# Film stage of a decoder kernel: feed-forward addition, outer norm and final norm of a group done one group later

## The chip, the cores and the metric

The kernel runs on all 8 cores of one Trainium2 chip, as one launch. The metric is device microseconds of the slowest core. Engines: PE is TensorE (matmuls; PEld its weight loads), DVE is VectorE, ACT is ScalarE, POOL is GpSimd, SP issues DMAs.

## The reference

A decoder of four layers on x of 32 batches x 128 tokens x 128 features, float32. The change lies in the tail of the first layer's cross attention, a block with a long convolution, a modulation ("film") and a feed-forward network. With `y` the convolved signal and `fo` the modulation (128 + 128 columns per token), that tail computes for each token:

```
y    = y * fo[:, :128] + (fo[:, 128:] + x)            # modulate
n    = layernorm(y) * g_ffn + b_ffn
h    = gelu(n @ W1 + b1)                              # 128 -> 512
y    = y + b2 + h @ W2                                # 512 -> 128, add_ffn
r    = (layernorm(y)) * g_norm_out + (x + b_norm_out) # outer
x    = layernorm(r)                                   # normed
```

## The kernel before

Every core runs the same program on its own order of the 32 batches; the cores exchange nothing in this stage. The program is a list of twelve stages, one after another, each closed by a barrier of all engines (`Scope.close`, L41 to L64). The stage that is touched is `film_ffn` (L3475); it comes after the convolution (`s4d_convolve`) and before the first expert stage. In the profile its work runs from 611.4 us (first `modulate`) to 749.2 us (last `normed`).

The 32 batches are cut in 8 groups of 4 (`GR`, `GROUPS`). `Y`, `FO` and `X` hold all batches in SBUF and are updated in place, so no transfer belongs to a group. The order on each engine is written out by hand, with semaphores in between, and each engine works its own list in order. For group g:

- **DVE** (L3654 to L3662). `modulate(g)` multiplies and adds (L3616, L3619), then `statistics` (L3606, L3609, L3611) gives mean and variance for the inner norm. `add_ffn(g)` (L3623) waits for the second matmul's result, adds it to the residual (L3627), and takes statistics. `outer(g)` (L3631) is eight scalar_tensor_tensor instructions on 128x128 (four at L3636, four at L3642) and statistics. `normed(g)` (L3648) is four instructions that write `X`. In iteration i of its loop, DVE does modulate(i), normed(i-3), outer(i-2), add_ffn(i-1).
- **POOL** (L3518 to L3536). Per iteration i: the residual addition on 128x512 (L3521) for group i; `power` (L3516), a 128x4 power to -1/2, for the outer norm of group i-2 and for the final norm of group i-3; then `power` for the inner norm of group i, which waits for modulate(i), the shift (L3530, L3532), and two additions on 128x512 (L3535, L3536).
- **ACT** (L3577 to L3593). For group g: four normalizations to `xn` (L3584), which wait for the shift of group g; a copy of the transposed tile (L3587); four gelus (L3593), one behind each up projection.
- **PE** (L3557 to L3571). For group g: four transposes (L3562), then `down(g-1)`, the second matmul of the group before (L3554, 16 matmuls), then the four up projections of group g (L3570). `down(7)` comes last. `py` has two buffers in PSUM, `ph` one.

A semaphore that closes a ring: PE's `down(i-1)` stands behind the transposes of group i, and in DVE's list `modulate(i+1)` stands behind `add_ffn(i-1)`:

```
                if 0 <= i - 2 < GROUPS:
                    outer(i - 2)
                if 0 <= i - 1 < GROUPS:
                    add_ffn(i - 1)
```

Of the kernel before, what the change touches and what calls it, by code (L numbers as in the profile page):

```python
# [3474 lines left out]
def film_ffn(core):  # L3475
# [4 lines left out]
    GROUPS = B // GR  # L3480
# [24 lines left out]
    def of(buffer, g):  # L3505
        return buffer[:, g * GR:(g + 1) * GR, :]

    with nc.Block() as block:
        @block.gpsimd
        def _(pool):  # L3510
            given.wait(pool)
            wide_b2, wide_bo = (v[:].unsqueeze(1).to_broadcast([T, GR, D]) for v in (b2, bo))

            def power(k, g):
                pool.wait_ge(var_eps[k], g + 1)
                return pool.tensor_tensor(rs[k][:, g, :], ve[k][:, g, :], core.neghalf[:, 0:GR], ALU.pow).then_inc(rstd[k], 1)  # L3516

            for i in range(GROUPS + 3):  # L3518
                if i < GROUPS:

                    pool.tensor_tensor(of(FO, i)[:, :, D:2 * D], of(FO, i)[:, :, D:2 * D], of(X, i), ALU.add).then_inc(R.residual, 1)  # L3521
                if 0 <= i - 2 < GROUPS:
                    power(1, i - 2)
                if 0 <= i - 3 < GROUPS:
                    power(2, i - 3)
                if i < GROUPS:
                    power(0, i)

                    pool.wait_ge(rstd[0], i + 1)
                    pool.tensor_tensor(shift[:, i, :].unsqueeze(2), mv[0][:, i, :, 0:1], rs[0][:, i, :].unsqueeze(2), ALU.mult).then_inc(R.shift_ready, 1)  # L3530
                    pool.wait_ge(R.shift_ready, 2 * i + 1)
                    pool.tensor_scalar(shift[:, i, :], shift[:, i, :], -1.0, None, ALU.mult).then_inc(R.shift_ready, 1)  # L3532

                    pool.wait_ge(R.xt_ready, i + 1)
                    pool.tensor_tensor(of(FO, i)[:, :, 0:D], of(Y, i), wide_b2, ALU.add).then_inc(R.xtb_ready, 1)  # L3535
                    pool.tensor_tensor(of(FO, i)[:, :, D:2 * D], of(X, i), wide_bo, ALU.add).then_inc(R.xb_ready, 1)  # L3536
# [58 lines left out]
        @block.vector  # L3595
        def _(dve):
            given.wait(dve)

            dve.wait_ge(R.bias_psum, 1)
            dve.tensor_tensor(b1[:], b1[:], py[0][:, 0, 0:FC], ALU.add).then_inc(R.scaled_w, 1)  # L3600
            dve.wait_ge(R.scaled_w, 1)
            dve.tensor_scalar(w1[:], w1[:], gf[:, 0:1], None, ALU.mult).then_inc(R.weights_ready, 1)

            def statistics(k, src, g):
                for b in range(GR):
                    dve.bn_stats(st[k][:, g, b, :], src[:, b, :]).then_inc(stats[k], 1)  # L3606
                dve.wait_ge(stats[k], GR * (g + 1))
                for b in range(GR):
                    dve.bn_aggr(mv[k][:, g, b, :], st[k][:, g, b, :]).then_inc(mean_var[k], 1)  # L3609
                dve.wait_ge(mean_var[k], GR * (g + 1))  # L3610
                dve.tensor_scalar(ve[k][:, g, :].unsqueeze(2), mv[k][:, g, :, 1:2], LN_EPS, None, ALU.add).then_inc(var_eps[k], 1)  # L3611

            def modulate(g):

                y = of(Y, g)
                dve.tensor_tensor(y, y, of(FO, g)[:, :, 0:D], ALU.mult).then_inc(R.modulated, 1)  # L3616
                dve.wait_ge(R.modulated, g + 1)
                dve.wait_ge(R.residual, g + 1)
                dve.tensor_tensor(y, y, of(FO, g)[:, :, D:2 * D], ALU.add).then_inc(R.xt_ready, 1)  # L3619
                dve.wait_ge(R.xt_ready, g + 1)  # L3620
                statistics(0, y, g)

            def add_ffn(g):  # L3623
                dve.wait_ge(R.y_psum, g + 1)
                dve.wait_ge(R.xtb_ready, g + 1)
                dve.wait_ge(R.xn_ready, GR * (g + 1))
                dve.tensor_tensor(of(Y, g), py[g % 2][:], of(FO, g)[:, :, 0:D], ALU.add).then_inc(R.xt2_ready, 1)  # L3627
                dve.wait_ge(R.xt2_ready, g + 1)
                statistics(1, of(Y, g), g)

            def outer(g):  # L3631

                if g >= 2:
                    dve.wait_ge(R.done, GR * (g - 1))
                for b in range(GR):
                    dve.scalar_tensor_tensor(out=rm[g % 2][:, b, :], in0=Y[:, g * GR + b, :], scalar=mv[1][:, g, b, 0:1], in1=go[:],  # L3636
                                             op0=ALU.subtract, op1=ALU.mult).then_inc(R.scaled, 1)
                dve.wait_ge(R.scaled, GR * (g + 1))
                dve.wait_ge(rstd[1], g + 1)
                dve.wait_ge(R.xb_ready, g + 1)  # L3640
                for b in range(GR):
                    last = dve.scalar_tensor_tensor(out=rm[g % 2][:, b, :], in0=rm[g % 2][:, b, :], scalar=rs[1][:, g, b:b + 1],  # L3642
                                                    in1=of(FO, g)[:, b, D:2 * D], op0=ALU.mult, op1=ALU.add)
                last.then_inc(R.sum_ready, 1)
                dve.wait_ge(R.sum_ready, g + 1)
                statistics(2, rm[g % 2], g)

            def normed(g):  # L3648
                dve.wait_ge(rstd[2], g + 1)
                for b in range(GR):  # L3650
                    dve.tensor_scalar(X[:, g * GR + b, :], rm[g % 2][:, b, :], mv[2][:, g, b, 0:1], rs[2][:, g, b:b + 1],
                                      ALU.subtract, ALU.mult).then_inc(R.done, 1)

            for i in range(GROUPS + 3):  # L3654
                if i < GROUPS:
                    modulate(i)
                if 0 <= i - 3 < GROUPS:
                    normed(i - 3)
                if 0 <= i - 2 < GROUPS:
                    outer(i - 2)  # L3660
                if 0 <= i - 1 < GROUPS:
                    add_ffn(i - 1)  # L3662
            dve.wait_ge(R.done, B)
    s.close(given)

# [129 lines left out]
```

## Time and profile before

| what | value |
|---|---|
| median of 3 runs | 2068.04 us |
| the runs | 2080.35, 2062.58, 2068.04 us |
| the profiled execution, its own time | 2072.51 us |
| its span on the slowest core (core 5) | 2070.8 us |
| spans of the other cores | 2013.7 to 2061.3 us |
| film stage on core 5 | 611.4 to 749.2 us, 137.8 us |

The time of an execution is that of its slowest core and stands 1.7 us above the span, from the first to the last instruction. Times in the trace count from the start of that span. A view called timeline merges equal instructions of one engine that follow each other into one line: start, length, and how many.

### The profile page before, as it was taken

The numbers are of one execution on the slowest core, as the hardware profiler recorded it, in microseconds if no ns is written. First come the engines' busy times: TensorE is split into PE (matmuls) and PEld (weight loads), VectorE is DVE, ScalarE is ACT, GpSimd is POOL, SyncE is SP. The second block draws the span as 40 slices with busy tenths as digits, with TensorE's granted clock in tenths as the row PEclk, the third lists the DMA queues.
The fourth block names the chain that finished last, engine by engine and source line by source line (L and its number), as shares of the span: only waits on it lengthen the run. The fifth ranks groups of instructions, "written<-read, shape, count | busy, mean of one in ns | idle before, by whom it ended". The sixth has DMA issues, their size and how long they took to land. (4 is left out here: it accounts for less than half of the span.)

```text
span 2070.8 us, 36406 instructions; the slowest of 8 cores (2013.7 to 2070.8 us)
## 1 busy us (share of the span) xinstructions
PE 1451.7 (70%) x12492; PEld 1142.6 (55%) x12492; DVE 1269.7 (61%) x4529; ACT 791.4 (38%) x2205; POOL 766.9 (37%) x1084
## 2 busy tenths in 40 slices
PE   5989965777766664964639988844944665678668
PEld 4777754555544453942327766644933554556446
DVE  2568778999935744859954666654827544343432
ACT  2545544555533311632324444432711052322332
POOL 1689864766644513532320221224550100110300
PEclk9999975777767766978757899856967786877779
DMA  3000003210040041320003000076320002003000
GB/s 85 2 2 2 3 4 87 68 27 8 5 116 1 1 41 30 53 59 8 13 3 107 8 7 8 4 77 77 75 66 6 1 10 93 11 13 100 1 1 6
DMA packets 90390, 66.67 MB, mean 32 GB/s; under 512 B 28360, under 2 KB 84160, under 8 KB 89952
## 3 DMA queue, kind: packets, MB, share of 16 engines
q1 hardware_dynamic: 82160, 51.57, 11.7%
q0 software_dynamic: 5168, 11.91, 3.0%
q8 instruction: 102, 1.67, 0.3%
q10 hardware_dynamic: 2880, 0.86, 0.2%
q14 instruction: 80, 0.66, 0.1%
HBM read 52.49 MB, written 11.83 MB: 31 GB/s over the span
## 5 line engine op out<-in xcount | busy, mean ns | idle before, releaser
L3232 DVE MATCH_REPLACE8 topk_W<-topk_m,topk_W 128x120 f32<-128x120 f32 x384 | 98.3, 267 | 0.0
L1326 DVE TENSOR_REDUCE L0self_mpad<-L0self_bank 128x8 f32<-128x1024 f32 x64 | 75.4, 1219 | 28.6 <-PE L0self_bank L1155 28.6
L452 POOL TENSOR_TENSOR L1x_ss<-L1x_ss,neghalf 128x2 f32<-128x2 f32 x32 | 22.6, 707 | 177.3 <-DVE L1x_ss L834 177.3
L1263 ACT ACTIVATE L0self_PT<-L0self_bank 128x1024 f32<-128x1024 f32 x64 | 65.5, 1024 | 44.5 <-PE L0self_bank L1170 44.5
L3226 DVE MAX8 topk_m<-topk_W 128x8 f32<-128x120 f32 x384 | 79.7, 269 | 0.0
L505 PE MATMUL L1x_bank<-L1x_q,L1x_k 32*120 32x128 f32 x1024 | 79.4, 301 | 0.0
L1170 PE MATMUL L0self_bank<-L0self_mT,L0self_sel 32*128 32x128 f32 x1024 | 77.9, 292 | 0.8 <-DVE L0self_mT L1341 0.4
L1170 PEld LDWEIGHTS L0self_bank<-L0self_mT,L0self_sel 32*128 32x128 f32 x1024 | 65.3, 194 | 14.1 <-ACT L0self_mT L1276 6.9
L505 PEld LDWEIGHTS L1x_bank<-L1x_q,L1x_k 32*120 32x120 f32 x1024 | 66.4, 196 | 11.0 <-issue 3.7
L689 ACT ACTIVATE L1x_PT<-L1x_bank 120x1024 f32<-120x1024 f32 x64 | 62.2, 1025 | 8.2 <-PE L1x_bank L505 8.2
L2037 POOL DMA_INDIRECT L0ffn_xb<-L0ffn_rows,L0ffn_source x39 | 38.7, 991 | 68.4 <-DVE L0ffn_source L2324 41.7
L2037 POOL DMA_INDIRECT L1ffn_xb<-L1ffn_rows,L1ffn_source x39 | 38.1, 977 | 64.2 <-issue 44.3
L3197 ACT ACTIVATE topk_chosen_ex<-topk_m,topk_nmx 128x32 f32<-128x32 f32 x128 | 39.5, 309 | 50.3 <-DVE topk_m L3226 50.3
L895 DVE COPY L1x_k<-L1x_bank 128x480 f32<-128x480 f32 x32 | 21.1, 658 | 60.4 <-PE L1x_bank L596 60.4
L3066 POOL TENSOR_TENSOR topk_film<-topk_film,topk_bf 128x256 f32<-128x256 f32 x32 | 34.0, 1063 | 63.2 <-ACT topk_film L3163 63.2
L2195 ACT ACTIVATE L0ffn_hT<-L0ffn_ph,L0ffn_b1c 128x128 f32<-128x128 f32 x156 | 44.7, 370 | 32.9 <-PE L0ffn_ph L2130 19.3
L705 ACT ACTIVATE L1x_oT<-L1x_bank 128x128 f32<-128x128 f32 x32 | 8.9, 278 | 123.0 <-PE L1x_bank L533 123.0
L3117 PE MATMUL topk_bank<-topk_aT,topk_V 120*128 120x128 f32 x64 | 22.4, 447 | 45.6 <-ACT topk_aT L3167 45.6
L3516 POOL TENSOR_TENSOR filmffn_rs<-filmffn_ve,neghalf 128x4 f32<-128x4 f32 x24 | 26.9, 1130 | 72.8 <-DVE filmffn_ve L3611 72.8
L3131 PE MATMUL topk_bank<-topk_wf,topk_cT 128*128 128x512 f32 x64 | 52.8, 923 | 1.1 <-ACT topk_cT L3173 1.1
L2195 ACT ACTIVATE L1ffn_hT<-L1ffn_ph,L1ffn_b1c 128x128 f32<-128x128 f32 x156 | 44.6, 370 | 22.6 <-PE L1ffn_ph L2130 12.6
L3109 PE MATMUL topk_bank<-topk_diag,topk_P 128*120 128x128 f32 x256 | 44.8, 329 | 10.5 <-POOL topk_diag L3085 10.5
(854 smaller groups left out, 4836.7 us busy)
## 6 DMA issues: line engine op xcount, KB each, us to landing
toeplitz<-s4d_kernel SPq DMA_DIRECT2D x8, 1024.0 KB, 5.7
L2experts_table<-in_L_experts SPq DMA_DIRECT2D x8, 514.5 KB, 9.2
L3experts_table<-in_L_experts SPq DMA_DIRECT2D x8, 514.5 KB, 10.7
L0ffn_W<-in_L_experts_w SPq DMA_DIRECT2D x1, 4096.0 KB
L1ffn_W<-in_L_experts_w SPq DMA_DIRECT2D x1, 4096.0 KB
L0ffn_finished<-L0ffn_z SPq DMA_DIRECT2D x9, 256.0 KB
L1ffn_finished<-L1ffn_z SPq DMA_DIRECT2D x9, 256.0 KB
L0ffn_rows<-X SPq DMA_DIRECT2D x1, 2048.0 KB, 23.0
```

What stands on the lines that cost most here:

```text
L505: last = pe.matmul(scores[0:K, j, c * T:(c + 1) * T], k4[rows, c, :], q4[rows, c, :], start=True, stop=True)
L689: act.activation(PTs[p][:, own], scores[0:K, own].rearrange("k j (c t) -> k j c t", t=T), ACT.Exp, scale=scale).then_inc(pT_ready[half], 1)
L1170: last = pe.matmul(scores[:, j, c * T:(c + 1) * T], sel[rows(j), c, :], mT[half][rows(j), :], start=False, stop=True, skip_group_check=True)
L1263: act.activation(PTs[n % 2][:, own], scores[:, own, :].rearrange("k j (c t) -> k j c t", t=T), ACT.Exp, scale=-scale).then_inc(P_ready[hal ...
L1326: dve.tensor_reduce(mpad[half][:, own, 0:4], scores[:, own, :].rearrange("t j (c k) -> t j c k", k=T), AX.X, ALU.max).then_inc(max_ready[h ...
L2037: pool.indirect_dma_start(xb[:, k, :], None, rows, bass.IndirectOffsetOnAxis(ap=source[:, k:k + 1], axis=0)).then_inc(x_in[k % XS], 16)
L2195: act.activation(hT[k % 2][:, side], ph[k % 2][:, side], ACT.Gelu if first else ACT.Relu, bias=b1c[:, f, k:k + 1]).then_inc(R.h_ready, 1)
L3109: last = pe.matmul(aT_ps, P[d % 2][:, h, :], diag[:, h, :], start=h == 0, stop=h == H - 1)
L3131: pe.matmul(film_ps, cT[:], wf[:], start=True, stop=True).then_inc(R.film_psum, 1)
L3197: act.activation(chosen_ex[:, h], m8[n % 2][:, :, h, :], ACT.Exp, bias=nmx[n % 2][:, h:h + 1], scale=scale, accum_out=sm[n % 2][:, h:h + 1 ...
L3226: dve.max(m8[n % 2][:, q, h, :], W[:, h, :] if q else scores[:, h, :]).then_inc(R.sorted_, 1)
L3232: dve.match_replace(W[:, h, :], m8[n % 2][:, q, h, :], W[:, h, :] if q else scores[:, h, :], TAKEN).then_inc(R.taken, 1)
```

## The change

Groups are numbered the same, and no instruction is added, removed or changed in shape. On DVE add_ffn, outer and normed are each done one iteration later, and both loops, DVE's and POOL's, have one iteration more. On POOL the two powers that belong to the outer and the final norm are done one iteration later too. The power of the inner norm, and everything on PE and ACT, stays where it is.

```diff
--- before.py
+++ after.py
@@ -3515,14 +3515,14 @@
                 pool.wait_ge(var_eps[k], g + 1)
                 return pool.tensor_tensor(rs[k][:, g, :], ve[k][:, g, :], core.neghalf[:, 0:GR], ALU.pow).then_inc(rstd[k], 1)
 
-            for i in range(GROUPS + 3):
+            for i in range(GROUPS + 4):
                 if i < GROUPS:
 
                     pool.tensor_tensor(of(FO, i)[:, :, D:2 * D], of(FO, i)[:, :, D:2 * D], of(X, i), ALU.add).then_inc(R.residual, 1)
-                if 0 <= i - 2 < GROUPS:
-                    power(1, i - 2)
                 if 0 <= i - 3 < GROUPS:
-                    power(2, i - 3)
+                    power(1, i - 3)
+                if 0 <= i - 4 < GROUPS:
+                    power(2, i - 4)
                 if i < GROUPS:
                     power(0, i)
 
@@ -3651,15 +3651,15 @@
                     dve.tensor_scalar(X[:, g * GR + b, :], rm[g % 2][:, b, :], mv[2][:, g, b, 0:1], rs[2][:, g, b:b + 1],
                                       ALU.subtract, ALU.mult).then_inc(R.done, 1)
 
-            for i in range(GROUPS + 3):
+            for i in range(GROUPS + 4):
                 if i < GROUPS:
                     modulate(i)
+                if 0 <= i - 4 < GROUPS:
+                    normed(i - 4)
                 if 0 <= i - 3 < GROUPS:
-                    normed(i - 3)
+                    outer(i - 3)
                 if 0 <= i - 2 < GROUPS:
-                    outer(i - 2)
-                if 0 <= i - 1 < GROUPS:
-                    add_ffn(i - 1)
+                    add_ffn(i - 2)
             dve.wait_ge(R.done, B)
     s.close(given)
```

## Rows read from the trace of the kernel before

**Rows 1.** The page of the profile, its first line.

```profile
span 2070.8 us, 36406 instructions; the slowest of 8 cores (2013.7 to 2070.8 us)
```

**Rows 2.** Waits in 611 to 750 us: total, times, longest.

```profile
DVE Y L3627 <- PE filmffn_py L3554: 36.3, 7, 12.1
ACT filmffn_xn L3584 <- POOL filmffn_shift L3532: 31.0, 7, 10.7
```

**Rows 3.** Timeline, DVE, one lap: start, length, [idle before, releaser].

```profile
665.28 0.69 DVE L3627 TENSOR_TENSOR Y<-filmffn_py,FO 128x512 f32<-128x512 f32 x1 [3.26 <-PE filmffn_py L3554]
...
667.40 0.68 DVE L3616 TENSOR_TENSOR Y<-Y,FO 128x512 f32<-128x512 f32 x1
...
670.24 1.10 DVE L3651 TENSOR_SCALAR X<-filmffn_rm,filmffn_mv,filmffn_rs 128x128 f32<-128x128 f32 x4
...
672.43 3.16 DVE L3642 SCALAR_TENSOR_TENSOR filmffn_rm<-filmffn_rm,filmffn_rs,FO 128x128 f32<-128x128 f32 x4
...
676.95 0.17 DVE L3611 TENSOR_SCALAR filmffn_ve<-filmffn_mv 128x4 f32<-128x4 f32 x1
681.32 0.69 DVE L3627 TENSOR_TENSOR Y<-filmffn_py,FO 128x512 f32<-128x512 f32 x1 [4.20 <-PE filmffn_py L3554]
```

**Rows 4.** Timeline, POOL, the same lap.

```profile
667.57 2.39 POOL L3516 TENSOR_TENSOR filmffn_rs<-filmffn_ve,neghalf 128x4 f32<-128x4 f32 x2 [5.95 <-DVE filmffn_ve L3611]
670.41 1.03 POOL L3516 TENSOR_TENSOR filmffn_rs<-filmffn_ve,neghalf 128x4 f32<-128x4 f32 x1 [0.46 <-DVE filmffn_ve L3611]
...
672.54 0.33 POOL L3532 TENSOR_SCALAR filmffn_shift<-filmffn_shift 128x4 f32<-128x4 f32 x1
...
675.41 1.31 POOL L3521 TENSOR_TENSOR FO<-FO,X 128x512 f32<-128x512 f32 x1
```

**Rows 5.** Timeline, ACT, groups 1 and 7.

```profile
626.92 1.64 ACT L3584 ACTIVATE filmffn_xn<-Y,filmffn_shift,filmffn_rs 128x128 f32<-128x128 f32 x4
...
637.91 0.69 ACT L3593 ACTIVATE filmffn_hT<-filmffn_ph,filmffn_b 128x512 f32<-128x512 f32 x1 [0.17 <-PE filmffn_ph L3570]
...
719.79 1.65 ACT L3584 ACTIVATE filmffn_xn<-Y,filmffn_shift,filmffn_rs 128x128 f32<-128x128 f32 x4 [3.50 <-POOL filmffn_shift L3532]
```

**Rows 6.** Timeline, PE, first and last groups.

```profile
620.13 6.17 PE L3570 MATMUL filmffn_ph<-filmffn_xT,filmffn_w 128*128 128x512 f32 x8 [0.78 <-ACT filmffn_xT L3587]
628.61 1.12 PE L3562 MATMUL filmffn_tp<-ident,filmffn_xn 128*128 128x128 f32 x4 [2.31 <-ACT filmffn_xn L3584]
629.52 4.91 PE L3554 MATMUL filmffn_py<-filmffn_w,filmffn_hT 128*128 128x128 f32 x32
634.27 3.60 PE L3570 MATMUL filmffn_ph<-filmffn_xT,filmffn_w 128*128 128x512 f32 x8
...
643.97 6.16 PE L3554 MATMUL filmffn_py<-filmffn_w,filmffn_hT 128*128 128x128 f32 x32
...
732.81 3.84 PE L3554 MATMUL filmffn_py<-filmffn_w,filmffn_hT 128*128 128x128 f32 x32 [0.78 <-ACT filmffn_hT L3593]
```

**Rows 7.** Timeline, POOL and DVE, start of the stage.

```profile
626.52 1.26 POOL L3521 TENSOR_TENSOR FO<-FO,X 128x512 f32<-128x512 f32 x1
...
634.47 0.69 DVE L3627 TENSOR_TENSOR Y<-filmffn_py,FO 128x512 f32<-128x512 f32 x1 [12.06 <-PE filmffn_py L3554]
...
644.11 1.03 DVE L3611 TENSOR_SCALAR filmffn_ve<-filmffn_mv 128x4 f32<-128x4 f32 x1
```

**Rows 8.** Timeline, DVE, end of the stage.

```profile
728.63 0.69 DVE L3627 TENSOR_TENSOR Y<-filmffn_py,FO 128x512 f32<-128x512 f32 x1 [4.63 <-PE filmffn_py L3554]
...
732.98 1.11 DVE L3651 TENSOR_SCALAR X<-filmffn_rm,filmffn_mv,filmffn_rs 128x128 f32<-128x128 f32 x4 [2.13 <-POOL filmffn_rs L3516]
...
737.79 0.69 DVE L3627 TENSOR_TENSOR Y<-filmffn_py,FO 128x512 f32<-128x512 f32 x1
...
748.09 1.11 DVE L3651 TENSOR_SCALAR X<-filmffn_rm,filmffn_mv,filmffn_rs 128x128 f32<-128x128 f32 x4 [1.12 <-POOL filmffn_rs L3516]
```

**Rows 9.** Windows, engines, then PEclk, DMA share, GB/s.

```profile
640.00:655.00 15.00, 10.50 (x44) 8.24 (x44) 9.62 (x36) 5.00 (x9) 7.32 (x8) 0.77 0.00 1
```

## The prediction

> **What bounds the kernel now.** The first line of the page says what is timed: the slowest core spans 2070.8 us, the others down to 2013.7 [rows 1]. The film stage is 137.8 us of it on that core. A window in the middle of the stage shows no engine full (PE 10.5 us of 15, DVE 9.6, POOL 7.3, ACT 5.0) and no transfers, a DMA share of 0.00 [rows 9]. Such a stretch is bound by a ring of waits, and the view of waits names two sides of it: DVE sits 36.3 us before add_ffn for PE's second matmul, and ACT sits 31.0 us before the inner normalization for POOL's shift [rows 2].
>
> The timeline shows the ring. The addition of group 2 starts at 665.28, that of group 3 at 681.32: one lap is 16.04 us. Within it DVE does add_ffn, modulate (from 667.40), normed (670.24), outer and statistics, up to 677.12, which is 11.84 us of work without a gap, and then waits 4.20 us for PE [rows 3]. PE's part of the lap (transposes, down, up) can't start earlier, since the shift it needs comes out of modulate, and modulate stands in DVE's list behind the add_ffn that waits for the down batch one place ahead. From the ACT rows, the normalization of group 1 starts at 626.92 and that of group 7 at 719.79 [rows 5]: 92.87 us for six laps, 15.48 us each.
>
> **What the change does to the ring.** No instruction, DMA or queue entry is added; SP has nothing here. DVE's modulate(i+1) now stands behind add_ffn(i-1) of a down batch that is a whole lap old. So the shift is ready a lap earlier, and what ends last is either the ring of PE and ACT alone or DVE's own work. I price both.
>
> Ring of PE and ACT, from the one lap in which the shift was ready in time, that of group 1. Normalizations start at 626.92 [rows 5], transposes at 628.61 (1.69 later), down at 629.52 (0.91), up at 634.27 (4.75) [rows 6], last gelu from 637.91 to 638.60 (4.33) [rows 5]. The next normalization is released there: 1.69 + 0.91 + 4.75 + 4.33 = 11.68, less the 0.10 by which 626.92 itself overlaps the gelu before it (I take 11.6). Its one soft term is the down batch, whose length follows the clock: 3.84 us at the best (the last batch), 6.16 at the worst [rows 6]. That makes the lap 10.7 to 13.0 us. I take 4.75, since it was measured behind an idle gap of 2.31 us before the transposes, and the new lap leaves the same gap (the 4.33 of gelus end 0.73 after up, plus 1.69).
>
> DVE's own lap: 11.84 us, the measured run of its work [rows 3]. It contains collisions: the four instructions of L3642 took 3.16 us beside POOL's wide additions. Near the end, where POOL is idle, normed, outer and statistics go from 732.98 to 737.79, 4.81 us for what takes 6.88 from 670.24 to 677.12 [rows 3, 8]: 2.1 us of a lap are collisions, DVE's lap would be 9.8 us without them, and L3642 about 0.27 us for one of its four. POOL's chain is triggered by modulate's end (power at 670.41, wide additions from 672.87 to 676.72 [rows 4]), and DVE does the same instructions behind modulate as before, so the two meet in the same places; I keep 11.84. POOL itself is busy 9.1 us a lap (667.57 to 676.72) [rows 4], below both.
>
> The Trainium skill speaks to these collisions ("SBUF — State Buffer", section "Who interferes with whom"): a VectorE instruction with two SBUF inputs and a GpSimd instruction that reads SBUF exclude each other for a whole instruction, whichever starts first. The 3.16 us agree with it. By that rule the danger of this change is that DVE, now without idle time, has a third of POOL's wide additions in its way instead of two; its price is in the rivals, from rows.
>
> Start. POOL's residual addition for group 2 is done at 627.78 and the addition of group 0 doesn't start before 634.47, after 12.06 us of idle DVE [rows 7]: modulate(2), 2.84 us (667.40 to 670.24 [rows 3]), goes into that hole at no cost. Add_ffn(0) is then followed by modulate(3) and outer(0), where it was modulate(2) and outer(0): DVE is free at 645.14 as before [rows 7]. If the hole weren't there, 2.8 us would be lost once. PE: the normalization of group 2 is released by the last gelu at 638.5, since its shift is ready by then (modulate(2) is over at about 630, and a shift comes 2.6 us behind its modulate, 670.24 to 672.87 [rows 3, 4]). So down(1) ends at 638.5 + 1.69 + 0.91 + 4.75 = 645.9, and add_ffn(1) starts there.
>
> Middle. DVE: add_ffn(5) four laps later, 645.9 + 4 x 11.84 = 693.3. PE: down(5) ends at 645.9 + 4 x 11.6 = 692.3, down(6) at 703.9. DVE is just the later one at group 5.
>
> End. From 728.63 to 737.79 the last laps of before have no modulate, a wait of 2.13 us for POOL's powers, normed, outer and statistics: 9.16 us from one addition to the next [rows 8]. So DVE could start add_ffn(6) at 702.5, but down(6) ends at 703.9, and add_ffn(7) starts at 703.9 + 9.16 = 713.1. Down(7) is done by then: up(7) and its gelus end at 703.9 + 4.33 = 708.2, and the last batch took 3.84 us [rows 6]. Behind the last addition stands what stood there before, 749.20 - 737.79 = 11.41 us [rows 8]. The stage ends at 724.5 instead of 749.2: **24.7 us** saved. Put together: six laps of 11.6 for six of 15.48 is 23.3, and the rest is add_ffn(7), which came 18.0 us after the last normalization before and now comes about 16.7 after it.
>
> Nothing waits beside the stage for a fixed time: no transfer is under way in it [rows 9], and the barrier behind it passes the gain on. Against the profiled execution, 2072.5 (1.7 outside the span), it makes 2047.8; that execution stands 4.5 above the median of the runs, 2068.0, so I predict 2068.0 - 24.7 = **2043.3 us**, 1.2% less. A measurement of this kernel can tell about 1% (20.7 us) from no change.
>
> Bounds of the terms. Down batches all at 3.84: PE's lap falls to 10.7 and DVE binds throughout, add_ffn(1) at 645.1, add_ffn(5) at 692.5, two end laps of 9.16, 710.8, end 722.2: 27.0 saved. DVE free of collisions (9.8 a lap): PE binds, still 24.7. Down batches all at 6.16: first down at 647.3, laps of 13.0, down(6) at 712.3, add_ffn(7) behind down(7) at about 723, end 734.4: 14.8 saved.
>
> **Rivals.**
>
> A. The clock makes the down batches long. For it: batches of 6.16 us stand in the trace [rows 6]. Against: they follow idle gaps of 5 to 6 us on PE, which the change takes away. All at 6.16: 14.8 us saved, 2053.2.
>
> B. POOL takes a third collision out of DVE's lap, 1.3 us less the 0.27 that the instruction takes alone: 12.85 a lap, add_ffn(5) at 697.3, two end laps, 715.6, end 727.0: 22.2 saved, 2045.8. For it: L3521 ran at 675.41 beside statistics, with only 4 us of slack behind it that are gone now [rows 3, 4]. Against: it ends at 676.72, before the place of the next addition.
>
> C. The gain is given back behind the stage. Cores differ by up to 57.1 us at the end with the same program [rows 1], so later stages hold waits that depend on when a core arrives. All cores win the same here, which speaks against it. If half the gain goes: 12 us saved, 2056.
>
> D. Slower. PE stays at the low level of its clock (1.2 GHz) throughout the stage, since every burst still begins behind a gap of 2.3 us. Then up takes 6.17 as at 620.13 and down 6.16 [rows 6]: a lap of 1.69 + 0.91 + 6.16 + 6.17 + 0.73 = 15.7, six of them 94, against 92.87. After group 7's normalization: 2.6 + 6.16 + 6.17 + 0.7, down(7) 6.2, then 11.41, 33.2 against 29.4 before. Together 4.9 us slower, 2073. It decides from a mean granted clock below about 0.55 in the stage. Against: the window shows 0.77 with longer gaps [rows 9], and each up batch but the first took 3.60.
>
> E. It doesn't do what it says: some other wait (py's two buffers, `xb_ready`, POOL's list) ties modulate to the down batch still. 2068. Against: down(g) waits for add_ffn(g-2), which DVE reaches before the modulate(g+1) that the transposes ahead of down(g) need anyway.
>
> **How the numbers follow.** Forecast 0.62 (own range 2036 to 2050: 22 to 27 saved, and some 5 us of spread between runs); A 0.14, B 0.07, C 0.10, D 0.03, E 0.04. Range 2033 to 2060: it takes in A, B, C and leaves out D, E and the far ends. Faster by over 1% means below 2047.4: most of the forecast (0.54), most of B (0.05), a part of A and C (0.05), 0.64; within 1%, the rest of these and E and D, 0.33; slower by over 1%, 0.03.
>
> **What would show it.** Six laps between ACT's normalizations of group 1 and group 7 near 11.8 us; DVE's wait for the down batch from 36.3 us to under 10; ACT's wait for the shift from 31.0 to a few us; L3642 still 3.16 us a lap; PE idle before transposes 2.3 to 3 us; the end of the stage 24.7 us earlier. I am wrong if add_ffn still waits 3 us or more a lap, if L3642 or modulate grew by over 1 us a lap, or if the stage got its 25 us and the span did not.

## The result and the profile after

| kernel | median of the runs | ratio to before, 95% interval |
|---|---|---|
| before | 2072.48 us, 10 runs | |
| changed | 2053.55 us, 10 runs | 0.9877, 0.9840 to 0.9913 |

The medians take in all runs, the ratio leaves disturbed ones out. By the ratio the change saves 1.23%, 25.5 us of 2072.5, with an interval of 18 to 33 us. The medians are 18.9 us apart, 0.91%. The forecast was 2043.3 us; the median of the changed kernel is 10 us above it. Of that, 4.4 us are the median of before, which went from 2068.04 us over 3 runs to 2072.48 over 10. Two further series on other occasions gave 0.9818 (0.9746 to 0.9890) and 0.9871 (0.9817 to 0.9924).

The view of the cores (span, mean granted clock of TensorE) shows that the profiled execution has two kinds of core:

```profile
core 0: 2033.1 us, clock 0.798
...
core 4: 2046.1 us, clock 0.768
core 5: 2052.0 us, clock 0.760
```

Cores 0 to 3, 6 and 7 stand for the first kind: their film stage takes 109.7 to 111.0 us, from the first modulate to the last normed, where all eight cores took 136.5 to 139.6 before. Cores 4 and 5 take 119.4 and 119.1. The page shows the slowest core, 5; the ring is read on core 0 first. Timeline of DVE on core 0, the first addition, one lap and then the additions alone; it answers to [rows 3] and [rows 8]:

```profile
630.45 0.69 DVE L3627 TENSOR_TENSOR Y<-filmffn_py,FO 128x512 f32<-128x512 f32 x1 [4.48 <-PE filmffn_py L3554]
...
641.04 0.68 DVE L3627 TENSOR_TENSOR Y<-filmffn_py,FO 128x512 f32<-128x512 f32 x1
...
643.15 0.68 DVE L3616 TENSOR_TENSOR Y<-Y,FO 128x512 f32<-128x512 f32 x1
...
645.99 1.11 DVE L3651 TENSOR_SCALAR X<-filmffn_rm,filmffn_mv,filmffn_rs 128x128 f32<-128x128 f32 x4
...
648.18 3.17 DVE L3642 SCALAR_TENSOR_TENSOR filmffn_rm<-filmffn_rm,filmffn_rs,FO 128x128 f32<-128x128 f32 x4
...
652.71 0.17 DVE L3611 TENSOR_SCALAR filmffn_ve<-filmffn_mv 128x4 f32<-128x4 f32 x1
652.81 0.69 DVE L3627 TENSOR_TENSOR Y<-filmffn_py,FO 128x512 f32<-128x512 f32 x1
...
664.61 0.69 DVE L3627 TENSOR_TENSOR Y<-filmffn_py,FO 128x512 f32<-128x512 f32 x1
...
676.40 0.69 DVE L3627 TENSOR_TENSOR Y<-filmffn_py,FO 128x512 f32<-128x512 f32 x1
...
688.19 0.69 DVE L3627 TENSOR_TENSOR Y<-filmffn_py,FO 128x512 f32<-128x512 f32 x1
...
692.54 1.11 DVE L3651 TENSOR_SCALAR X<-filmffn_rm,filmffn_mv,filmffn_rs 128x128 f32<-128x128 f32 x4 [2.13 <-POOL filmffn_rs L3516]
...
697.35 0.69 DVE L3627 TENSOR_TENSOR Y<-filmffn_py,FO 128x512 f32<-128x512 f32 x1
...
706.47 0.69 DVE L3627 TENSOR_TENSOR Y<-filmffn_py,FO 128x512 f32<-128x512 f32 x1
...
716.77 1.11 DVE L3651 TENSOR_SCALAR X<-filmffn_rm,filmffn_mv,filmffn_rs 128x128 f32<-128x128 f32 x4 [1.12 <-POOL filmffn_rs L3516]
```

Behind the first addition the wait for PE in front of L3627 is gone: modulate, normed, outer and statistics follow each other, and the next addition starts at once. The first lap, without a normed, takes 10.59 us, the next four 11.77, 11.80, 11.79 and 11.79; then two end laps of 9.16 and 9.12, each with a wait of about 2.1 us for POOL's powers, and 11.4 us to the end. All of DVE's waits for the down batch are 4.5 us on this core, all in front of the first addition, against 36.3 us in [rows 2] (38.0 on core 0 itself). POOL on the same lap, for [rows 4]:

```profile
643.32 2.39 POOL L3516 TENSOR_TENSOR filmffn_rs<-filmffn_ve,neghalf 128x4 f32<-128x4 f32 x2 [2.22 <-DVE filmffn_ve L3611]
646.16 1.03 POOL L3516 TENSOR_TENSOR filmffn_rs<-filmffn_ve,neghalf 128x4 f32<-128x4 f32 x1 [0.45 <-DVE filmffn_ve L3611]
...
648.30 0.33 POOL L3532 TENSOR_SCALAR filmffn_shift<-filmffn_shift 128x4 f32<-128x4 f32 x1
648.59 1.33 POOL L3535 TENSOR_TENSOR FO<-Y,filmffn_b 128x512 f32<-128x512 f32 x1
...
651.16 1.32 POOL L3521 TENSOR_TENSOR FO<-FO,X 128x512 f32<-128x512 f32 x1
```

It starts its power and its wide additions as far behind modulate as before, and L3642 takes the same 3.17 us beside them. PE on core 0, for [rows 6], and two windows of it (engines' busy time, then PEclk, DMA share, GB/s):

```profile
646.14 0.66 PE L3562 MATMUL filmffn_tp<-ident,filmffn_xn 128*128 128x128 f32 x4 [2.31 <-ACT filmffn_xn L3584]
646.63 3.74 PE L3554 MATMUL filmffn_py<-filmffn_w,filmffn_hT 128*128 128x128 f32 x32
650.20 3.60 PE L3570 MATMUL filmffn_ph<-filmffn_xT,filmffn_w 128*128 128x512 f32 x8
656.12 0.66 PE L3562 MATMUL filmffn_tp<-ident,filmffn_xn 128*128 128x128 f32 x4 [2.31 <-ACT filmffn_xn L3584]
```

```profile
646.00:650.00 4.00, 3.86 (x35) 3.87 (x36) 3.96 (x12) 0.68 (x2) 3.67 (x5) 1.00 0.00 0
650.00:654.00 4.00, 3.80 (x12) 1.54 (x10) 3.86 (x15) 2.22 (x4) 2.49 (x2) 1.00 0.00 0
```

Transposes wait 2.31 us for the normalization, as ahead of group 1 before. But they are 0.49 us in front of the down batch instead of 0.91, and down stands 3.57 us in front of up, at a granted clock of 1.00 (2.4 GHz). PE's lap is 9.98 us, and 1.8 us of each DVE lap are PE's to spare. One lap on each such core is longer, 11.5 us: on core 0 a down batch behind the same gap of 2.31 us took 4.86 us, at a granted clock of 0.58 from 666 to 670 us, and DVE did not wait for it. On core 5 it is different:

```profile
669.66 0.75 PE L3562 MATMUL filmffn_tp<-ident,filmffn_xn 128*128 128x128 f32 x4 [2.32 <-ACT filmffn_xn L3584]
670.24 5.73 PE L3554 MATMUL filmffn_py<-filmffn_w,filmffn_hT 128*128 128x128 f32 x32
675.79 4.38 PE L3570 MATMUL filmffn_ph<-filmffn_xT,filmffn_w 128*128 128x512 f32 x8
682.49 0.75 PE L3562 MATMUL filmffn_tp<-ident,filmffn_xn 128*128 128x128 f32 x4 [2.32 <-ACT filmffn_xn L3584]
```

```profile
676.00:680.00 4.00, 4.00 (x8) 1.35 (x7) 3.83 (x15) 2.07 (x3) 1.70 (x2) 0.81 0.00 0
```

Up takes 4.38 us instead of 3.60, at a granted clock of 0.81. This lap is 12.83 us, and PE's others there are 11.5 or 12.8 (14.8 the first). PE is late in most of them, and DVE waits 12.3 us in all.

### The profile page after: what moved, and what is told of

Its sections match the earlier page's. It is cut to its first block and busy times, and to the rows that moved or that the text cites. A ratio compares the mean times of both kernels' runs of the same rounds, so it can differ in the third digit from the quotient of the medians.

```text
span 2052.0 us, 36406 instructions; the slowest of 8 cores (2016.0 to 2052.0 us)
## 1 busy us (share of the span) xinstructions
PE 1495.5 (73%) x12492; PEld 1176.7 (57%) x12492; DVE 1275.3 (62%) x4529; ACT 798.2 (39%) x2205; POOL 765.0 (37%) x1084
## 3 DMA queue, kind: packets, MB, share of 16 engines
q1 hardware_dynamic: 82160, 51.57, 15.2%
## 5 line engine op out<-in xcount | busy, mean ns | idle before, releaser
L1170 PE MATMUL L0self_bank<-L0self_mT,L0self_sel 32*128 32x128 f32 x1024 | 86.0, 314 | 0.8 <-DVE L0self_mT L1341 0.4
L1170 PEld LDWEIGHTS L0self_bank<-L0self_mT,L0self_sel 32*128 32x128 f32 x1024 | 72.3, 214 | 16.0 <-DVE L0self_mT L1341 7.6
L2140 PE MATMUL L0ffn_py<-L0ffn_ws,L0ffn_hT 128*128 128x128 f32 x312 | 50.4, 313 | 0.8 <-ACT L0ffn_hT L2195 0.8
```

The lines of the kernel that those rows point to most:

```text
L1170: last = pe.matmul(scores[:, j, c * T:(c + 1) * T], sel[rows(j), c, :], mT[half][rows(j), :], start=False, stop=True, skip_group_check=True)
L2140: last = pe.matmul(py[k % 2][:, 0:D], hT[k % 2][:, f * 128:(f + 1) * 128], ws[k % WL][:, F + f * D:F + (f + 1) * D], start=False, stop=f = ...
```

## The experiments

All stage times are from the first modulate to the last normed on a core, and the ones in this table are of the cores with up batches of 3.60 us, the usual kind. Laps are from one L3627 to the next, up to the end laps. "None formed" means that too few executions were left for a ratio. Diffs are cut to the lines that matter, with conditions left out.

| kernel | ratio to before | stage, us | laps, us |
|---|---|---|---|
| before | | 136.5 to 138.1 | 14.2 to 16.5 |
| changed, three times | 0.9877, 0.9818, 0.9871 | 109.6 to 111.0 | first 10.6 to 12.0, then 11.8 |
| relock | 0.9918 (0.9886 to 0.9949) | 121.8 to 127.4 | 11.8 to 17.9 |
| after_nobo | none formed | 106.6 to 109.4 | first 10.0 to 11.5, then 11.8, last 10.8 |
| outer_first | 0.9820 (0.9748 to 0.9892) | 100.8 to 102.4 | first 10.6 to 12.1, then 10.6 to 11.6 |
| before_half | 0.9964 (0.9893 to 1.0034) | 122.1 to 123.7 | 13.1 to 13.9 |
| after_half | 0.9864 (0.9796 to 0.9932) | 109.6 to 109.7 | first 11.1 to 13.8, then 11.8 |
| three_late | 0.9938 (0.9869 to 1.0007) | 115.1 | first 13.8, then 11.8 |
| late_eps | none formed | 101.7 to 102.3 | 10.0, 10.6 |
| after_early_xn | 0.9862 (0.9798 to 0.9926) | 109.8 to 112.7 | first 10.6, then 11.8 |
| eps_early_xn | 0.9869 (0.9811 to 0.9927) | 97.7 to 99.3 | 9.5, 10.6 |

**The changed kernel again** (after_again, after_second), no edit.

> The changed kernel again, as the yardstick for the three others on this chip. Theory: some 25 us below the kernel before (ratio 0.984 to 0.991). On a core whose PE runs at granted clock 1.00 the additions L3627 follow each other every 11.8 us with no wait for PE, and PE's lap is about 10.0 us; DVE binds.

> The changed kernel once more, beside the two others: stage 110.7 us on cores at granted clock 1.00, the kernel 25 us below the kernel before (ratio 0.982 to 0.991).

The stages are as expected: 110.6 to 110.8 us on all eight cores of the first, 109.6 to 110.8 in the second. The ratio of the second, 0.9871, lies in the expected span; that of the first, 0.9818 (0.9746 to 0.9890), just below it.

**relock** puts the old condition back, by one wait and without the old order:

```diff
 def modulate(g):
     y = of(Y, g)
+    if g >= 2:
+        dve.wait_ge(R.y_psum, g - 1)
     dve.tensor_tensor(y, y, of(FO, g)[:, :, 0:D], ALU.mult)
```

> The changed kernel with one wait more: modulate(g) waits for down(g-2), as it did in the kernel before through DVE's order. Nothing else differs. Theory (the ring through modulate was the bound): the wait gives back most of the gain, except the 2.1 us of add_ffn and statistics that no longer stand between the down batch and modulate. A lap of about 15.5 - 2.1 = 13.4 us, the stage some 124 us, 12 to 15 us slower than the changed kernel, so about 10 to 13 us below the kernel before. Rival (the gain comes from the new order alone, or from DVE's idle time being filled by other work): the same time as the changed kernel within 4 us.

The median of the stage over the cores is 124.2 us, as expected. The kernel is 0.8% below before, 17 us of 2088 with an interval of 11 to 24, a little more than the 10 to 13 expected; the changed kernel is 1.8% below in the same series (1.2% and 1.3% in the others). On core 1, modulate of DVE (here L3618) waits for the down batch and comes 13.1 us after the one before, and ACT's normalizations are as far apart:

```profile
681.91 0.69 DVE L3618 TENSOR_TENSOR Y<-Y,FO 128x512 f32<-128x512 f32 x1 [1.21 <-PE filmffn_py L3554]
...
691.59 0.69 DVE L3629 TENSOR_TENSOR Y<-filmffn_py,FO 128x512 f32<-128x512 f32 x1
...
695.04 0.69 DVE L3618 TENSOR_TENSOR Y<-Y,FO 128x512 f32<-128x512 f32 x1 [1.24 <-PE filmffn_py L3554]
```

```profile
687.44 1.65 ACT L3584 ACTIVATE filmffn_xn<-Y,filmffn_shift,filmffn_rs 128x128 f32<-128x128 f32 x4 [1.40 <-POOL filmffn_shift L3532]
...
700.55 1.65 ACT L3584 ACTIVATE filmffn_xn<-Y,filmffn_shift,filmffn_rs 128x128 f32<-128x128 f32 x4 [1.39 <-POOL filmffn_shift L3532]
```

So one wait, with nothing else changed, gives back half of the stage's gain: 124.2 us stands between 110.7 and 137. That half is shown. The other half no run isolates. The lap of 13.1 us against 15.5 fits what I expected of it, that add_ffn and its statistics, 2.1 us a lap, no longer stand between the down batch and modulate.

**before_half, after_half** cut the down batch in both kernels; they leave out half of the second product:

```diff
-for f in range(FC):
-    last = pe.matmul(py[g % 2][:, b, :], hT..., w2[:, f, :], start=f == 0, stop=f == FC - 1)
+for f in range(FC // 2):
+    last = pe.matmul(py[g % 2][:, b, :], hT..., w2[:, f, :], start=f == 0, stop=f == FC // 2 - 1)
```

> The kernel before with only 2 of the 4 accumulation steps of the down batch (8 matmuls instead of 16 a group): it leaves out half of the second feed-forward product. Theory (the down batch stands on the ring of before): every lap loses half of its down batch of 3.8 to 6.2 us, so 2 to 3 us each, the stage falls from 137.5 by 14 to 20 us, and DVE's wait before L3627 shrinks by as much. Rival (the batch is beside the path): stage unchanged within 2 us.

> The changed kernel with the same cut: it leaves out half of the second feed-forward product. Theory (on cores at granted clock 1.00 DVE's own lap of 11.8 us binds and PE has 1.8 us to spare): PE's lap falls from 10.0 to about 8.1 us, the stage stays at 110.7 us within 2 us. Rival (PE's ring still binds): 10 us or more off the stage.

Both as expected in the stage. The same cut takes 14 us off that of before (13 to 17 core by core) and 1 us off that of the changed kernel, whose laps stay at 11.8 us. That is DVE binding, shown by taking PE's work away. (In the whole kernel before_half shows 0.4%, not clear of no change.) The 14 us are the low end of what I expected, since the halved batch of before still takes 3.62 us, nearly what the whole one took at its best, 3.84 [rows 6]. PE on core 0 of before_half:

```profile
648.04 3.62 PE L3554 MATMUL filmffn_py<-filmffn_w,filmffn_hT 128*128 128x128 f32 x16
651.45 4.01 PE L3570 MATMUL filmffn_ph<-filmffn_xT,filmffn_w 128*128 128x512 f32 x8
661.03 1.11 PE L3562 MATMUL filmffn_tp<-ident,filmffn_xn 128*128 128x128 f32 x4 [5.57 <-ACT filmffn_xn L3584]
```

**three_late** does everything of add_ffn, outer, normed and their powers one more group later (GROUPS + 5).

> The changed kernel with add_ffn, outer, normed and their powers another group later (GROUPS + 5). Theory (one group of slack takes modulate off the ring, more buys nothing; DVE has 11.8 us of work a lap either way): the stage within 3 us of the 110.7 of the changed kernel; one end lap with a wait of 2.1 us for the powers more, one hole before the first addition (4.5 us) less. Rival (the down batch still holds DVE somewhere in the changed kernel): 5 us or more faster.

4.4 us slower, outside the 3 us I allowed. The laps are 11.8 us as expected. The start costs more: modulate(3) now also stands ahead of the first addition and waits 5.3 us for POOL's residual addition, and the first addition comes 27.1 us into the stage instead of 23.3. That is 3.8 of the 4.4 us. The rest is in the laps: a third end lap of 9.1 us takes the place of a middle one, but the first lap is 13.8 us instead of 10.6. One group of distance was enough, and a second is paid for, at the start above all.

**after_nobo** takes one of POOL's three wide additions away; it leaves out the addition of b_norm_out:

```diff
-pool.tensor_tensor(of(FO, i)[:, :, D:2 * D], of(X, i), wide_bo, ALU.add).then_inc(R.xb_ready, 1)
...
-dve.wait_ge(R.xb_ready, g + 1)
...
-in1=of(FO, g)[:, b, D:2 * D]
+in1=X[:, g * GR + b, :]
```

> The changed kernel without POOL's addition of b_norm_out (L3536) and without its wait; outer reads X directly. It leaves out the addition of b_norm_out. Theory (DVE's lap of 11.8 us with two collisions binds now): one collision of about 1.0 us a lap goes, the lap falls to about 10.8, the stage is 5 to 7 us shorter than in the changed kernel on cores whose PE is at granted clock 1.00, and less (0 to 2 us) on cores at 0.81, where PE binds. Rival (PE and ACT bind everywhere): no change of the stage, below 1 us.

A miss: 1.5 us, not 5 to 7. L3642 (here L3640) still takes 3.16 us. DVE, then POOL, on core 5:

```profile
665.98 3.16 DVE L3640 SCALAR_TENSOR_TENSOR filmffn_rm<-filmffn_rm,filmffn_rs,X 128x128 f32<-128x128 f32 x4
...
670.60 0.69 DVE L3626 TENSOR_TENSOR Y<-filmffn_py,FO 128x512 f32<-128x512 f32 x1
```

```profile
666.38 1.33 POOL L3535 TENSOR_TENSOR FO<-Y,filmffn_b 128x512 f32<-128x512 f32 x1
667.68 1.31 POOL L3521 TENSOR_TENSOR FO<-FO,X 128x512 f32<-128x512 f32 x1
```

POOL's additions follow one another, so the residual addition moved into the place of the one removed, and L3640 still meets two. The third addition of the changed kernel fell beside the statistics, which lost nothing by it, so taking one of three away freed nothing. The last lap before the end laps, where no residual addition is left and one addition stands alone, fell to 10.8 us. The first lap fell too, from 10.6 to 10.0, and DVE then waited longer for PE (6.9 us in all on core 0 instead of 4.5). So what counts is how many additions DVE's two-input instructions meet, not how many there are. That the middle laps are DVE's and not PE's was right; that one addition less is one collision less was wrong.

**outer_first** changes the order of DVE's list:

```diff
 modulate(i)
-normed(i - 4)
 outer(i - 3)
 add_ffn(i - 2)
+normed(i - 4)
```

> The changed kernel with DVE's order modulate(i), outer(i-3), add_ffn(i-2), normed(i-4), so that the two-input instructions of outer come before POOL's wide additions and not beside them. Theory: L3642 falls from 3.17 to about 1.14 us a lap; statistics' last instruction or normed may meet a wide addition instead (0.5 to 1 us). DVE's lap 10 to 11 us, PE's 10.0: the stage 5 to 9 us shorter on cores at granted clock 1.00, 0 to 3 us on cores at 0.81; the kernel 4 to 8 us faster than the changed one. Rival (the collisions move with the POOL chain and cost the same in another place): lap 11.8, no gain.

The size came as expected in the stage, 8.5 us off, the reason only in part. The kernel was to be 4 to 8 us faster than the changed one; the ratios of the same series, 0.9820 and 0.9818, show no difference, and with intervals of 0.7% each way they could not show one of that size. Collisions in part moved (core 5):

```profile
661.03 2.15 DVE L3642 SCALAR_TENSOR_TENSOR filmffn_rm<-filmffn_rm,filmffn_rs,FO 128x128 f32<-128x128 f32 x4
...
664.53 1.02 DVE L3611 TENSOR_SCALAR filmffn_ve<-filmffn_mv 128x4 f32<-128x4 f32 x1
665.47 0.68 DVE L3627 TENSOR_TENSOR Y<-filmffn_py,FO 128x512 f32<-128x512 f32 x1
```

L3642 fell to 2.15 us, but L3611 at 664.53 takes 1.02 instead of 0.17; middle laps are 10.6 and 11.6 us, and all laps ahead of the end laps together give 2.6 us. The larger part, 5.9 us, comes from the first end lap on; an end lap takes 7.05 instead of 9.16 us:

```profile
687.83 0.69 DVE L3627 TENSOR_TENSOR Y<-filmffn_py,FO 128x512 f32<-128x512 f32 x1
...
689.96 1.11 DVE L3651 TENSOR_SCALAR X<-filmffn_rm,filmffn_mv,filmffn_rs 128x128 f32<-128x128 f32 x4
...
694.88 0.69 DVE L3627 TENSOR_TENSOR Y<-filmffn_py,FO 128x512 f32<-128x512 f32 x1
```

Normed(i-4) now comes behind add_ffn, when its powers are long done, and the wait of 2.1 us per end lap, three times in the changed kernel, is gone.

**late_eps** is outer_first with the last step of outer's statistics moved behind add_ffn:

```diff
-statistics(2, rm[g % 2], g)
+statistics(2, rm[g % 2], g, last=False)
...
 add_ffn(i - 2)
+finish(2, i - 3)
 normed(i - 4)
```

> The kernel with outer ahead of add_ffn (stage 102.0 us, laps of 11.59 us), and the last step of outer's statistics (L3611, one input plus a scalar, 1.02 us there beside POOL's wide addition, 0.17 alone) done after add_ffn. Theory (POOL's wide additions cost DVE only where one of its instructions that shares with POOL starts during them): L3611's collision of 0.85 us a lap goes, laps of 10.6 to 10.8 us in the middle, the stage 3 to 5 us shorter, 97 to 99 us, the kernel 3 to 5 us faster than with outer first. Rival (the collision moves to the next instruction): laps stay at 11.6.

Laps of 10.6 us as expected, but no shorter stage: the waits for PE came back (core 0).

```profile
669.93 0.66 DVE L3631 TENSOR_TENSOR Y<-filmffn_py,FO 128x512 f32<-128x512 f32 x1
...
680.52 0.66 DVE L3631 TENSOR_TENSOR Y<-filmffn_py,FO 128x512 f32<-128x512 f32 x1
...
690.17 0.69 DVE L3631 TENSOR_TENSOR Y<-filmffn_py,FO 128x512 f32<-128x512 f32 x1 [2.71 <-PE filmffn_py L3554]
...
698.22 0.69 DVE L3631 TENSOR_TENSOR Y<-filmffn_py,FO 128x512 f32<-128x512 f32 x1 [1.06 <-PE filmffn_py L3554]
```

DVE waits 8.7 us in all for down batches: 3.8 in the last two rows, 4.3 in front of the first addition and 0.7 in front of the next two. With DVE at 10.6 us and PE's ring at 9.97 the two are so close that PE is late at both ends.

**after_early_xn, eps_early_xn** take the 2.31 us gap out of PE's ring, in the changed kernel and in late_eps:

```diff
+normalize(0)
 for g in range(GROUPS):
-    normalize(g)
     act.activation(xT[g % 2][:], tp[g % 2][:], ACT.Copy)
+    if g + 1 < GROUPS:
+        normalize(g + 1)
     # four gelus of group g
```

> The changed kernel, but ACT normalizes group g+1 before the gelus of group g, so that PE's transposes follow its up batch without the 2.31 us gap. Theory (DVE's 11.8 us bind, PE has 1.8 us to spare already): laps stay at 11.79 us; the first wait of DVE for PE is 1 to 2 us shorter at most; stage 108.5 to 111 us. Rival (PE's gap still costs something in every lap): laps below 11 us, the stage 6 us or more shorter.

> Outer ahead of add_ffn, the last step of its statistics after add_ffn, and the early normalization on ACT. Theory: without the early normalization DVE's laps were 10.6 us and it waited 8.7 us in all for PE, whose ring of 9.97 us had become the bound at the start and the end; with the gap of 2.31 us out of PE's ring (7.7 us left) those waits go, so the same edit that does nothing to the changed kernel is worth 3 to 4 us here: stage 98 to 100 us against 102.2, and 11 to 13 us below the changed kernel's. Rival (DVE bound all the time, the waits were harmless): 102 us.

As expected in the laps: 11.8 us in the first. The start is a miss. DVE's first wait for PE was to be 1 to 2 us shorter; it is 6.1 us instead of 4.2 on five of eight cores, and the stage goes up to 1.7 us past my bound on six of eight. On core 1 the early normalization of group 1 waits 4.5 us for POOL's shift and holds the gelus of group 0 back behind it, so that down(0) and the first addition come 2 us later. In the second the stage falls from 102.2 to 99.2 us: the start loses the same 2 us on most cores, and the waits in the middle and, on six cores, at the end are gone. PE's transposes follow up without a gap (eps_early_xn, core 1):

```profile
645.09 3.60 PE L3570 MATMUL filmffn_ph<-filmffn_xT,filmffn_w 128*128 128x512 f32 x8
648.52 0.60 PE L3562 MATMUL filmffn_tp<-ident,filmffn_xn 128*128 128x128 f32 x4
```

That stage is 11.5 us shorter than the changed kernel's. In the whole kernel that is 0.6%, and the measurement doesn't show it: ratios of 0.9869 and 0.9871 in the same series, intervals of half a per cent each way. In the profiles the slowest cores are at 2029.7 and 2040.3 us. I take it as the best stage, and leave open whether the kernel is faster.

## Why the prediction was right, and where it was not, point by point

- **The ring through modulate bounds the stage, and the change opens it.** Right. relock shows it for half of the gain, which one wait gives back, and before_half shows that the down batch stood on the ring.
- **DVE's own lap, 11.84 us, collisions kept.** Right: 11.79 us, L3642 at 3.17. That POOL's chain meets DVE in the same places held to 0.01 us.
- **PE's ring, 11.6 us.** Wrong in size: 9.98 us on the usual core, 11.5 to 12.8 on cores 4 and 5. The term that was mis-sized is the down batch with its transposes, taken as 0.91 + 4.75 us from the only group with a short gap in front of it. It measured 0.49 + 3.57. That group had come right behind the first up batch, which ran at 6.17 us; in the changed kernel the following batches, all but one a core, begin at the full clock (1.00 in the window from 646). So I named PE as the later one from group 6 on, where DVE is.
- **The end.** Two laps of 9.16 us and 11.41: measured 9.16, 9.12, 11.41.
- **The start.** Modulate(2) in the hole: right. First addition at 23.1 us into the stage before, 23.6 after on core 0. Add_ffn(1) at 34.5 us, behind down(1): it came at 34.2, but down(1) was over before it and DVE set the time.
- **The sum.** 24.7 us predicted for the stage. Measured core by core it is 25.8 to 29.3 us on the usual cores, with a stage of 109.7 to 111.0 us where the bound for down batches at 3.84 gave 110.8 (27.0 saved). On core 5, the slowest, it is 18.7 us. By the ratio 25.5 us for the kernel, between the two. That the wrong PE lap did so little harm is luck: at 11.6 us it stood next to DVE's 11.84, so the sum came out nearly the same whichever engine was taken as the later one. Of the time, the range of 2033 to 2060 us holds the median of 2053.55; the forecast's own range, 2036 to 2050, does not.
- **Signs named.** DVE's wait for the down batch under 10 us: 4.5 on core 0, 12.3 on core 5. ACT's wait for the shift is left in front of group 0 only. Six laps of normalizations near 11.8: 10.5 us on core 0 (622.86 to 685.90), where PE runs ahead of DVE, 12.4 on core 5; this sign counted PE's lap as DVE's and missed.
- **Rivals.** A is what cores 4 and 5 do, though less far: 5.7 us down batches, and by a clock of 0.81 that also lengthens up, which A did not have. B did not happen in the middle laps (L3521 at 651.16 ends before 652.81). C: from the stage's end to the core's end, the median over the four cores of the die where this takes longer is 1316 us before and 1317, 1324 and 1313 in the three profiles of the changed kernel; in all thirteen profiles it is 1308 to 1325, with stages from 97.7 to 139.6 us. So nothing beyond that spread is given back. It also says that one pair of profiles is no measure: on core 5 the stage began 15.2 us later in the changed kernel's profile than in that of before, was 18.7 us shorter, and what followed was 15.3 us shorter. D: the granted clock between the first and the last addition rose, from 0.74 to 0.83 before to 0.96 on the six usual cores after (0.76 on cores 4 and 5). E is refuted by the laps.
- **The collisions.** L3642 took 3.17 us and L3611 (a tensor_scalar with one SBUF input) 1.02 us beside a wide addition, against 1.14 and 0.17 alone; bn_stats took 0.87 us for four and L3627 (one input in PSUM) 0.69 us, beside one or not. The Trainium skill, "SBUF — State Buffer", section "Who interferes with whom", says that only VectorE instructions with two SBUF inputs, or in a two-port mode, exclude GpSimd. The trace agrees for L3642, bn_stats and L3627. L3611 fits the rule only if it ran in a two-port mode, which no run here shows. My forecast for after_nobo went wrong by counting additions.

## What to carry to other kernels

When every engine is partly idle, look for the instruction that an in-order list holds behind a late wait though its own inputs are old, and price the ring without it engine by engine: here DVE's own work, 11.8 us, bounded the gain to 3.7 us of a lap of 15.5, and PE's ring at 10.0 lay only 1.8 us below it. A further group of distance bought nothing and cost 4.4 us, most of it at the start. Test which engine binds by cutting its rival's work in both kernels: the same cut was worth 14 us before and 1 us after. And look at the stage itself: changes of 8 to 12 us in it were plain in every core's trace and invisible in the kernel's ratio.

## What the runs showed of the hardware

A granted clock of 0.81 stood over whole stretches of some cores (up batches of 4.38 us instead of 3.60), beside the levels of 0.50 and 1.00. It was there on core 0 before as well (682 to 685 us, 0.81, an up batch of 4.38 us). It came on two cores together, 0 and 1 before, 4 and 5 in the changed kernel, while the up batches of the other six, all but the first, stayed at 3.60 us. Single cores of one execution differed by 8 us or more in this stage alone (119.1 against 111.0). Why those cores, no run shows.

In nearly every profile one die loses time in two later places, whichever kernel runs: from the last normed to the first L2467 some 207 us instead of 193, and from the last L1ffn_z to L2self_rs some 127 us instead of 106. In the profile of the changed kernel taken last, cores 0 to 3 have 192 to 196 and 107, cores 4 to 7 have 207 to 210 and 125 to 133. In that of before it was cores 4 to 7 too, in that of outer_first cores 0 to 3. The slower die sets the time, in each kernel alike, and the cause wasn't looked for.
